# Local attention over a four-tile ring, with two heads to a 128-row stack and scores in 64-row halves

## The diff under test

Queries are normalised too, on GpSimd, before the transposes. A stack then holds two heads one below the other (64 + 64 rows), so q and k take four transposes each instead of eight, and the high and low parts lie in tensors of their own. A score is now three 64-row matmuls of 256 columns (q_hi k_hi, q_lo k_hi, q_hi k_lo) and two 64-row ones that add the mask, issued alternately for the two heads of a stack, which occupy the upper and the lower rows of the array: 20 matmuls for four heads, where there were 12. VectorE's multiplications of the maximum by the norm and ScalarE's copies that doubled the stacks go. One inverse root of 16 values a row and one more addition and scaling go to GpSimd. The work is spread over more tiles: in the turn of tile t, PE projects t+2 and transposes x of t+3, stacks t+1, and makes the first scores of t+1 at the end of t; values have four buffers.

The diff, cut to GpSimd's front, PE's stacks, scores and order, and the orders of ScalarE and VectorE:

```diff
-                def front(f, tile, v):
+                def rotate_k(f, tile):
 
                     wait_alone(pool, kc_ok, f + 1, spare)
                     k3 = kc[:, :].rearrange("p (h d) -> p h d", h=H)
@@ -1118,23 +1099,42 @@
                     pool.tensor_tensor(tb[:, 1, :, D // 2:D], k3[:, :, 0:D // 2], row(3, D // 2, D),
                                        ALU.mult).then_inc(k_terms, 1)
                     pool.wait_ge(k_terms, f + 1)
-                    pool.tensor_tensor(ta[:, 1], ta[:, 1], tb[:, 1], ALU.add).then_inc(k_rot, 1)
-                    pool.wait_ge(ss_ok[1], f + 1)
-                    pool.tensor_tensor(rn[:, v, H:2 * H], ss[:, 1, H:2 * H], half[:, 0:H], ALU.pow).then_inc(rn_ok[1], 1)
-                    pool.wait_ge(rn_ok[1], f + 1)
-                    pool.wait_ge(k_rot, f + 1)
-                    pool.tensor_tensor(qd[:, 1, :, 0, :], ta[:, 1],
-                                       rn[:, v, H:2 * H].unsqueeze(2).broadcast_to([P, H, D]),
-                                       ALU.mult).then_inc(k_first, 1)
-                    pool.wait_ge(ss_ok[0], f + 1)
-                    pool.tensor_tensor(rn[:, v, 0:H], ss[:, 1, 0:H], half[:, 0:H], ALU.pow).then_inc(rn_ok[0], 1)
-
-                front(l * (TL + 1), slice(0, 1), 0)
+                    pool.tensor_tensor(ta[:, 1], ta[:, 1], tb[:, 1], ALU.add).then_inc(k_sum, 1)
+
+                def sum_q(f):
+                    pool.wait_ge(q_terms, f + 1)
+                    pool.tensor_tensor(qs[:, :, :], ta[:, 0], tb[:, 0], ALU.add).then_inc(q_sum, 1)
+
+                def roots(f):
+                    pool.wait_ge(ss_ok, f + 1)
+                    pool.tensor_tensor(rn[:, :], ss[:, 1, :], half[:, :], ALU.pow).then_inc(rn_ok, 1)
+
+                def scale(s, f, made):
+
+                    pool.wait_ge(rn_ok, s + 1)
+                    pool.wait_ge(q_sum, f + 1)
+                    if made is not None:
+                        pool.wait_ge(st_done, made)
+                    for z, src in enumerate((qs[:, :, :], ta[:, 1])):
+                        pool.tensor_tensor(qk[:, z], src, rn[:, z * H:(z + 1) * H].unsqueeze(2).broadcast_to([P, H, D]),
+                                           ALU.mult).then_inc(n_ok, 1)
+
+                rotate_k(l * NF, slice(0, 1))
+                sum_q(l * NF)
+                roots(l * NS)
+                scale(l * NS, l * NF, None)
+                pool.wait_ge(n_ok, 2 * l * NS + 2)
+                rotate_k(l * NF + 1, slice(1, 2))
+                sum_q(l * NF + 1)
                 with pool.Fori(0, B) as b:
                     with pool.Fori(0, TURNS) as q:
...
-                        m = (l * B + b) * TURNS + q
                         for u in range(U):
-                            front(U * m + l + u + 1, next_tile(q, u), (u + 1) % 2)
+                            t = U * ((l * B + b) * TURNS + q) + u
+                            roots(t + l * (NS - TL) + 1)
+                            scale(t + l * (NS - TL) + 1, t + l * (NF - TL) + 1, 2 * (t + l * (NS - TL)) + 2)
+                            pool.wait_ge(n_ok, 2 * (t + l * (NS - TL)) + 4)
+                            rotate_k(t + l * (NF - TL) + 2, tile_at(q, u, 2))
+                            sum_q(t + l * (NF - TL) + 2)
...
+                def stack(s):
+
+                    for j in range(HH):
+                        tr = pe.transpose((FQ, FK)[s][:, j * P:(j + 1) * P],
+                                          qk[:, s, 2 * j:2 * j + 2, :].rearrange("p a d -> p (a d)"), ident[:, :])
+                    tr.then_inc(st_done, 1)
+
+                def scores(hf, u):
+                    mk = (mask_q, mask_b[:, 2], mask_b[:, 1], mask_b[:, 2])[u % U]
+                    for j in range(2):
+                        jj = 2 * hf + j
+                        for z, (x, y) in enumerate(((q_hi, k_hi), (q_lo, k_hi), (q_hi, k_lo))):
+                            for a in range(2):
+                                rows = slice(D * a, D * (a + 1))
+                                pe.matmul(S[:, 2 * a + j, :], x[rows, jj, :], y[rows, jj].rearrange("p v n -> p (v n)"),
+                                          start=(z == 0), stop=False)
+                        for z in range(2):
+                            for a in range(2):
+                                rows = slice(D * a, D * (a + 1))
+                                mm = pe.matmul(S[:, 2 * a + j, :], ident_b[rows, z, :],
+                                               mk[rows, z, :], start=False, stop=z == 1)
                     mm.then_inc(s_done, 1)
...
-                            t, f = U * m + u, U * m + l + u
-                            turn_x(f + 1, (u + 1) % U, m + 1 if u < U - 1 else m + l + 2)
-                            scores(t, f, 0, mask_b[:, bass.ds(q, 1)] if u == 0 else
-                                   mask_b[:, 1:2] if u % 2 == 0 else mask_b[:, 2:3])
-                            turn_o(t)
-                            project(f + 1, 1)
-                            project(f + 1, 0)
-                            project_out(f)
+                            t = U * m + u
+                            x, f, s, o = t + l * (NX - TL), t + l * (NF - TL), t + l * (NS - TL), 2 * t + l * (2 * NS - 1 - 2 * TL)
+
+                            pe.wait_ge(o_ok, o + 1)
+                            mix(2 * t + 1, 1, (u - 1) % U)
+                            pe.wait_ge(hT_lo_ok, f + 3)
+                            project(FQ, 0, q_done)
+                            pe.wait_ge(o_ok, o + 2)
+                            turn_o()
+                            project(FK, 1, k_done)
+                            turn_p(t, 0, 1)
+                            pe.wait_ge(oT_lo_ok, s + 1)
                             turn_p(t, 0, 0)
-                            turn_p(t, 0, 1)
-                            scores(t, f, 1, mask_b[:, bass.ds(q, 1)] if u == 0 else
-                                   mask_b[:, 1:2] if u % 2 == 0 else mask_b[:, 2:3])
-                            stack(f + 1, 0)
-                            stack(f + 1, 1)
-                            mix(t, f, 0)
+                            scores(1, u)
+                            pe.wait_ge(n_ok, 2 * s + 4)
+                            pe.wait_ge(q_terms, f + 3)
+                            pe.wait_ge(sq_ok, f + 3)
+                            stack(0)
+                            stack(1)
+                            pe.wait_ge(v_ok, s + 2)
+                            project_out(s)
+                            mix(2 * t + 2, 0, u)
                             turn_p(t, 1, 0)
-                            project(f + 1, 2)
                             turn_p(t, 1, 1)
-                            stack(f + 1, 2)
-                            stack(f + 1, 3)
-                            mix(t, f, 1)
-                turn_o((l + 1) * TL)
-                project_out((l + 1) * TL + l)
+                            pe.wait_ge(st_lo_ok, 2 * s + 4)
+                            if u == U - 1:
+                                pe.wait_ge(mq_ok, m + 2)
+                            scores(0, u + 1)
+                            pe.wait_ge(y_ok, s + 2)
+                            project(FV, 2, v_done)
...
+                def expo(count, hf, c):
                     if c == 0:
-                        act.wait_ge(mx_ok, 2 * t + hf + 1)
+                        act.wait_ge(m_ok, count + 1)
                     for hh in (hf * HH + 2 * c, hf * HH + 2 * c + 1):
-                        e = act.activation(prob[:, hh].rearrange("p a n -> p (a n)"), S[:, hh % HH, :], ACT.Exp,
-                                           bias=mx[:, 1, hh:hh + 1], scale=rn[:, v, hh:hh + 1])
+                        e = act.activation(prob[:, hh].rearrange("p a n -> p (a n)"), S[:, 2 * (hh % 2) + c, :], ACT.Exp,
+                                           bias=mx[:, 0, hh:hh + 1])
                         if hh % 2:
                             e.then_inc(exp_ok, 1)
 
...
-                            t, f, v = U * m + u, U * m + l + u, (u + 1) % 2
-                            x_hi(f + 1)
-                            values(f, u % 2)
-                            o_hi(f)
-                            copy_k(f + 1)
-                            expo(t, 0, u % 2, 0)
-                            expo(t, 0, u % 2, 1)
-                            square(f + 1, 1)
-                            square(f + 1, 0)
-                            second(f + 1, 0)
+                            t = U * m + u
+                            x, f, s, o = t + l * (NX - TL), t + l * (NF - TL), t + l * (NS - TL), 2 * t + l * (2 * NS - 1 - 2 * TL)
+                            x_hi(x + 2, FK)
+                            expo(o, 0, 0)
+                            expo(o, 0, 1)
+                            values(f + 1, (u + 1) % U)
+                            act.wait_ge(ss_ok, s + 2)
+                            square(f + 2, 0)
+                            o_hi(s)
```

(173 more changed lines are left out.)

197 lines of the change are left out of this document (83 added, 114 removed).

## The computation

```python
H, D, WINDOW = 8, 64, 128
h = shift_token(x)                       # half of the columns, one row later
q, k, v = split(h @ wqkv, 3)             # 8 x 1024 rows, 256 -> 3 x 512
q = q / max(norm(q), 1e-12) * q_scale    # per head and row
k = k / max(norm(k), 1e-12) * k_scale
q, k = rotary_xpos(q, k)                 # x*cos + rotate_half(x)*sin, scaled
sim = (8 * q) @ k.T                      # 128 queries on their own and the previous 128 keys
sim = where(mask, -big, sim)
o = softmax(sim) @ v
x = x + o @ wo
x = x + gated_mlp(layernorm(shift_token(x)))
```

## The kernel as it stood

| What | Before |
|---|---|
| time, median of 3 runs | 5293.04 us |
| profiled execution: time, span | 5298.64 us, 5297.0 us |
| PE, DVE, ACT, POOL busy over the span | 88%, 66%, 51%, 43% |
| local attention 1, window 1940 to 3140 us: PE, DVE, ACT, POOL busy | 1090.90, 875.73, 690.59, 539.53 us |
| local attention 2, window 3540 to 4740 us: PE, DVE, ACT, POOL busy | 1099.60, 901.96, 717.17, 555.69 us |
| granted TensorE clock, window 2400 to 2600 us of local attention 1 | 0.96 |
| granted TensorE clock, window 3140 to 3500 us (MLP) | 1.00 |
| L1130, GpSimd's inverse root of 8 norms a row: mean of one | 1636 ns |
| L256, the same of 64 values a row in the causal block: mean of one | 10559 ns |

### Profiler output for the unedited kernel

One profiled execution on the slowest core, in us unless ns is written; L12 is line 12 of the kernel. 1 busy time (PEld: TensorE's weight loads), 2 busy tenths in 40 slices (PEclk: granted clock), 3 DMA queues, 4 the chain that ended last, 5 costly groups with the idle time before them and its releaser, 6 DMA issues.

```text
span 5297.0 us, 99651 instructions
## 1 busy us (share of the span) xinstructions
PE 4664.2 (88%) x35500; PEld 3680.8 (69%) x35500; DVE 3496.9 (66%) x6385; ACT 2724.7 (51%) x4775; POOL 2283.5 (43%) x1482
## 2 busy tenths in 40 slices
PE   5999999999999499999999989969999999989992
PEld 3555555555555288888888878858888888878881
DVE  4666666666666377777777745557777777765557
ACT  3555555555555265665556533335655655553330
POOL 5444435435344144444444434434444444444442
PEclk9999999999999699999999999989999999999996
DMA  1000000000000100000000011120000000001116
GB/s 62 25 2 25 25 2 25 25 2 26 21 6 17 57 18 17 17 18 17 19 17 17 16 43 49 49 64 18 18 19 17 17 17 17 17 26 40 49 49 220
DMA packets 153118, 160.38 MB, mean 30 GB/s; under 512 B 10267, under 2 KB 143414, under 8 KB 152758
## 3 DMA queue, kind: packets, MB, share of 16 engines
q1 hardware_dynamic: 147990, 139.45, 8.3%
q10 hardware_dynamic: 4896, 17.83, 1.0%
HBM read 102.42 MB, written 54.82 MB: 30 GB/s over the span
## 4 chain that ended last, share of the span: by engine, by line
PE 43%; DVE 11%; issue 8%; ACT 2%; DMA 1%; POOL 1%; DVEq 1%; SPq 0%; POOLq 0%
PE l_F L1198 12%; PE l_F L1325 5%; PE l_T L1325 5%; PE l_O L1252 4%; PE l_T L1237 3%; DVE l_mx L1568 3%; DVE l_mx L1571 3%; PE l_S L1336 2%; PE l_F L1216 2%; PE l_S L1227 2%; ACT l_prob L1390 1%; DVE l_ss L1536 1%; PE l_F L1336 1%; PE l_O L1336 1%; PE l_S L1229 1%
## 5 line engine op out<-in xcount | busy, mean ns | idle before, releaser
L659 DVE TENSOR_REDUCE a_pm<-a_S 128x2 f32<-128x1024 f32 (+3 forms) x768 | 729.6, 954 | 450.5 <-PE a_S L340 331.5
L536 ACT ACTIVATE a_pT<-a_ST 128x1024 f32<-128x1024 f32 (+3 forms) x792 | 642.1, 811 | 453.3 <-PE a_ST L340 344.4
L1116 POOL TENSOR_TENSOR l_ta<-l_kc,l_tab 128x512 f32<-128x512 f32 x130 | 168.0, 1293 | 1036.3 <-ACT l_kc L1371 1036.3
L1390 ACT ACTIVATE l_prob<-l_S,l_mx,l_rn 128x256 f32<-128x256 f32 x1024 | 493.8, 566 | 194.1 <-DVE l_mx L1571 194.1
L1237 PE MATMUL l_T<-l_ident,l_prob 128*128 128x128 f32 x2048 | 321.4, 293 | 197.2 <-ACT l_prob L1390 197.2
L1252 PE MATMUL l_O<-l_v,l_pT 128*128 128x65 f32 x4096 | 485.8, 272 | 0.0
L1252 PEld LDWEIGHTS l_O<-l_v,l_pT 128*128 128x128 f32 x4096 | 477.5, 192 | 0.0
L1152 POOL TENSOR_TENSOR m_hid_lo<-m_hid,m_hid_hi 128x512 fp32r<-128x512 f32 x192 | 248.9, 1297 | 494.7 <-ACT m_hid_hi L1462 493.5
L256 POOL TENSOR_TENSOR a_st<-a_st,a_half 128x64 f32<-128x64 f32 x33 | 348.5, 10559 | 215.0 <-DVE a_st L642 214.7
L1237 PEld LDWEIGHTS l_T<-l_ident,l_prob 128*128 128x128 f32 x2048 | 255.9, 151 | 242.2 <-ACT l_prob L1390 214.7
L365 PE MATMUL a_ST<-a_qmT,a_kT 64*128 64x512 f32 (+3 forms) x1584 | 335.6, 420 | 67.0 <-ACT a_pT L536 65.2
(11 more groups left out here) (237 smaller groups left out, 13131.1 us busy)
## 6 DMA issues: line engine op xcount, KB each, us to landing
m_x<-states SPq DMA_DIRECT2D x34, 512.0 KB, 4.0
l_xt<-states SPq DMA_DIRECT2D x130, 128.0 KB, 2.1
states<-l_yb SPq DMA_DIRECT2D x130, 128.0 KB, 1.7
states<-m_y SPq DMA_DIRECT2D x32, 512.0 KB, 3.0
a_xr<-x SPq DMA_DIRECT2D x9, 1024.0 KB, 6.2
a_xb<-x SPq DMA_DIRECT2D x9, 1024.0 KB, 8.2
states<-a_xr SPq DMA_DIRECT2D x9, 1024.0 KB, 4.4
f_y<-states ACTq DMA_DIRECT2D x18, 512.0 KB, 4.8
```

The source lines that it names most:

```text
L536: act.activation(pT[:, r % NP, 2 * p:2 * p + 2, q0:BANK], ST[:, :, q0:BANK], ACT.Exp).then_inc(exp_ok, 1)
L659: dve.tensor_reduce(pm[:, 2 * p:2 * p + 2, at:at + 1], S[v % 2][:, :, 0:k1 - k0], AX.X, ALU.max, negate=True).then_inc(max_ok, 1)
L1390: e = act.activation(prob[:, hh].rearrange("p a n -> p (a n)"), S[:, hh % HH, :], ACT.Exp, bias=mx[:, 1, hh:hh + 1], scale=rn[:, v, hh:hh ...
```

## A guess before measuring

PE bounds local attention: 18.6 us a tile, 16.4 us of it work; less 0.9 for stacks, with scores and some waiting, 15.8 us. Gain 2.8 us times 128, some 360 us: 4930 us, range 4830 to 5050 us.

## Timing with the edit

Change in run time: -6.6%.

The changed kernel took 4945.01 us (median of 4 runs, 4935.03 to 4964.95), the kernel before 5291.77 us in the runs beside it: a ratio of 0.9345, interval 0.9328 to 0.9361, or 347 us less. The profiled execution of the changed kernel spans 4963.1 us.

A forecast was written before the change was run, and what follows sets the result against it.

The forecast's parts named there:

- The sum: Local attention tile: 16.4 us of work less 0.9 gives 15.5 us, 14.7 to 15.8 with scores; 15.8 us taken.
- the clock's share: Old local attention: granted clock of 0.96, against 1.00 in the MLP, costs another half microsecond or so a tile.
- The reason given for the wait's end: Second half's probabilities: stacks, output projection and values now lie after their scores, so most of the 1.6 us wait goes.
- eight of sixteen stack transposes: PE's stacks in local attention: the change takes these away, 0.87 us less in a tile.
- Scores: Open term of the local attention tile: between 0.8 us less and 0.3 us more, depending on whether weight loads hide.
- The strongest way to the other side: Half-row matmuls don't overlap (2.1 us more), GpSimd's chain opens a 2 us wait; kernel 5420 us; chance of slower 0.06.
- a few tenths of a microsecond for waits behind GpSimd's longer root: Local attention tile: GpSimd's root, of sixteen values and ahead of the stacks, may leave a few tenths of waiting.
- the prediction's bound for weight loads that hide: Scores in local attention: six matmul pairs and eight mask matmuls take about 1.15 us, or 1.7 us if loads show.

## Review

### Why the prediction was right

The forecast was 4930 us, faster, within 4830 to 5050 us; measured were 4945 us against 5292 us before, a ratio of 0.9345 (0.9328 to 0.9361). The forecast gain was about 360 us, the measured one 347 us.

**Main cause.** Most of the gain is a wait of TensorE that ended, with the clock it had cost. In each tile of the old local attention TensorE stood still for about 1.6 us before it could transpose the second half's probabilities, and in the tiles where the lower clock followed, the projection behind the wait ran at 0.42 us a matmul instead of 0.23 us. The old kernel with nothing changed but VectorE's product of maximum and norm left out of the chain (the exponential's scale was then a column of ones, so the queries' norm was left out) took 5060.99 us, a ratio of 0.9534 (0.9513 to 0.9554): 247 us of the 347 us, with the wait down from 1.52 to 0.41 us and the granted clock up from 0.96 to 1.00. All of TensorE's instructions were still there and in the old order.

**Tile by tile.** The sum put the old tile at 18.6 us with 16.4 us of work, and the new one at 15.8 us; 15.84 us was measured. With the product left out, the old order took 16.78 us a tile at full clock with 0.41 us of waiting, so its work is 16.4 us, as predicted. Of the 2.8 us saved in a tile, 1.6 us are the wait, 0.6 us the clock (18.6 - 1.6 - 16.4) and 0.5 us less work. The prediction called the clock's share half a microsecond or so.

**The reason given for the wait's end was incomplete.** The prediction said that the wait goes because more work lies between the scores and the probabilities. The distance did grow, from 2.6 to 4.07 us, but with the old distance put back the changed kernel took only 29 us more (ratio 0.9399, 0.9383 to 0.9414), with 0.26 us of waiting in a tile and the clock at 1.00. What the prediction didn't use is that the chain itself became shorter: 4.29 us before, from the last score to the first transposed probability. The product in it took 1.04 us for 128 x 4 numbers, and the maximum began 0.83 us after the scores, behind other work in VectorE's order. In the changed kernel neither remedy is needed alone: with the product put back at the new distance it took 4955 us, no measurable change; with both undone it took 5030 us (ratio 0.9491, 0.9475 to 0.9507), 77 us more. Even that is far from the old kernel: the product then took 0.57 us, the maximum began 0.11 us after the scores and four exponentials took 1.57 instead of 1.93 us, and the chain was 2.87 us. That VectorE's earlier start accounts for about 0.7 us of the difference is read from the timelines; no run changed VectorE's order alone. Nor did a run give the old kernel the longer distance alone: by subtraction its chain of 4.29 us would stick out of 4.07 us by 0.2 us.

**Why the small product was slow.** VectorE's product of maximum and norm ran from 2534.55 to 2535.59 us, and a GpSimd scaling ran from 2534.53 to 2535.57 us; in the first half of the tile, without GpSimd beside it, the same product took 0.16 us. Put back into the changed kernel, as a product with ones, it met other GpSimd instructions and again ended with them: 0.57 us long it ended at 2406.84 us and GpSimd's at 2406.82 us, and, with the new distance kept, 0.67 us long at 2402.82 us and 2402.80 us. The Trainium skill, "SBUF — State Buffer", section "SBUF: two separate sides", says that a VectorE instruction with two inputs in SBUF and a GpSimd instruction that reads SBUF exclude each other, and that the later one is blocked to the other's end. The traces agree: the product took three different times, and in all three cases began second and ended within 0.02 us of GpSimd's instruction. How long the product itself worked in that time isn't seen apart.

**Less work on TensorE: the terms were right.** The prediction took 0.87 us off a tile for eight of sixteen stack transposes. Issuing each stack transpose twice in the changed kernel cost 107 us, 0.83 us in each of the 130 tiles that are stacked (ratio 0.9548, 0.9521 to 0.9575). This also shows that nothing else paces the new attention. Scores were bounded between 0.8 us less and 0.3 us more in a tile; four heads went from 1.55 to 1.37 us, about a third of a microsecond less in a tile, with 0.21 us of the 1.37 us a pause. A pause of 0.17 us ahead of them, told below, takes almost all of that third back.

**The strongest way to the other side did not come.** It was that half-row matmuls don't overlap and cost 2.1 us more in a tile. They do overlap: forty matmuls take less time than twenty-four did. With their order changed to one head after the other, the two heads' matmuls still started 0.01 us apart (2406.20 and 2406.21 us), one matmul shifted, and the kernel took only 49 us more (ratio 0.9437, 0.9413 to 0.9461). The Trainium skill, "TensorE: Matmul & The Clock Gate", Part 3, section "The mechanism", says that weights for other rows of the array are loaded ahead of matmuls in flight, that matmuls on different rows run at once, and that matmuls start in program order. This run agrees on the overlap but not on the order: the lower head's first matmul (2406.21 us) started ahead of the upper head's third (2406.32 us), which stands before it in the program.

**What was given back, and where luck came in.** The prediction kept a few tenths of a microsecond for waits behind GpSimd's longer root. Those waits did not come; two other losses did. Timeline of the changed kernel, GpSimd's last scaling, VectorE's part of the output and TensorE's weight loads:

```profile
2401.59 0.59 PEld L1223 LDWEIGHTS l_T<-l_ident,l_prob 128*128 128x128 f32 x4
2401.65 0.68 DVE L1527 TENSOR_TENSOR l_oT_lo<-l_T,l_oT_hi 128x512 fp32r<-128x512 f32 x1
2402.01 1.05 POOL L1119 TENSOR_TENSOR l_qk<-l_ta,l_rn 128x512 f32<-128x512 f32 x1
...
2402.46 0.42 PEld L1223 LDWEIGHTS l_T<-l_ident,l_prob 128*128 128x128 f32 x4 [0.27 <-issue]
...
2403.04 0.19 PEld L1210 LDWEIGHTS l_S<-l_k_hi,l_q_hi 64*128 64x128 f32 x2 [0.17 <-issue]
...
2404.41 0.86 PEld L1199 LDWEIGHTS l_F<-l_ident,l_qk 128*128 128x128 f32 x8 [0.21 <-issue]
```

GpSimd is done at 2403.06 us, 1.36 us before the stacks start at 2404.42 us. The first loss: the second four transposes write over the output's transposes, which VectorE has read only at 2402.33 us; they begin 0.13 us later, after a gap of 0.27 us. The program orders these two, and the trace calls the gap "issue"; that it costs 0.27 us of a tile was not tried.

The second loss is a pause of the loads, with nothing in the profile to wait for, at each change between work on 128 rows and work on half of them: 0.17 us going in and 0.21 us coming out, twice each in a tile. From 2200 to 2600 us these pauses are 19.1 us in 25 tiles, 0.76 us each, and the old local attention has none at its scores. The prediction had no term for them, though the kernel before shows one of 0.17 us in its causal block (at 1008.56 us, a half-row load behind 128-row transposes). That the change of rows is their cause is read from their places; no run took them away.

Without the pause behind them four heads of scores take 1.16 us, which is the prediction's bound for weight loads that hide (1.15 us). So the old work of 16.4 us, less 0.87 us for the stacks and 0.78 us for the scores, plus 0.76 and 0.27 us of losses, is 15.8 us, and 15.84 us was measured. That the forecast also said 15.8 us is in part luck: it took nothing off for the scores, which saved 0.78 us and lost it again in pauses that it did not know of, and its few tenths of waiting came behind VectorE's read and not behind GpSimd's root.

### What to carry to other kernels

When the bottleneck engine waits once in every tile, time both the chain it waits for, link by link, and the work that lies between, and ask of a change what it does to each: here leaving out one product of 128 x 4 numbers ended 1.1 us of waiting with all of TensorE's work in place, and the shorter chain with 1.5 us more work in between left slack. A tiny instruction can be a microsecond of a chain if it ends only with another engine's instruction. Count the changes between full and half rows when matmuls are split to run side by side: four of them cost 0.76 us a tile here, about what the side-by-side scores saved. Price a wait with the slower clock behind it: 1.1 us less waiting brought 1.8 us a tile in the old kernel (18.6 to 16.78 us).

### What the runs showed that was not expected

- A product of 128 x 4 numbers took 0.16 us alone and 0.57, 0.67 or 1.04 us beside GpSimd, where it ended with GpSimd's instruction, and leaving it out was worth 247 us of 5292 us.
- After waits of 1.52 us the clock fell in some tiles (0.64 granted over 2536.70 to 2541.50 us in one of them: the higher of its two levels, 2.4 GHz, for part of it and 1.2 GHz for the rest); with waits of 0.41 us in every tile it stayed at 1.00 over 400 us.
- Two heads' half-row matmuls overlapped even when issued one head after the other, at 1.61 us for four heads instead of 1.37 us side by side; the lower head's matmul started ahead of one of the upper head's that stands before it in the program.
- TensorE's loads paused for 0.17 us ahead of half-row work and for 0.21 us behind it, at every change in 400 us.
